# First sums of a graph network: gathers through eight buffers, six in each body, and VectorE's loops placed at the head of a fetch block

## What was changed

Gathered rows go through eight buffers, now a tensor of their own, and take their indices straight from `natd`, with no copy. The first 64 gathers are issued before the first add; after that each body of adds carries six gathers, one or two to a pair. GpSimd's program is unrolled in Python instead of a loop. Five small stores to `e_d` that only advanced a semaphore become increments. A scratch tensor (`uz`) moves to where the gathered rows were. VectorE's first sums run eight bodies a turn, and all of VectorE's loops made by `staged`, and its loop over layers, are made with a placement of their head (`head_slot`) or a hint on the back edge.

```diff
+AHEAD = 8
+RATE = 6
+def fetched(eng, lo, hi, long=False):
+    if eng.engine != mybir.EngineType.DVE:
+        return eng.Fori(lo, hi)
+    if long:
+        return eng.bass.Fori(lo, hi, engines=bass.OrderedEngineSet([eng.engine]), hint_back_edge=True)
+    return eng.bass.Fori(lo, hi, engines=bass.OrderedEngineSet([eng.engine]), head_slot={eng.engine: 0})
...
-    with eng.Fori(0, turns) as j:
+    with fetched(eng, 0, turns) as j:
...
-        G = flags[:, at:at + 4 * ET * F].rearrange("p (w k f) -> p w k f", w=4, k=ET)
+        G = sb("fs_G", [P, AHEAD, ET, F])
...
-        gathered = [v["pool_sem"](f"gathered{w}") for w in range(4)]
+        gathered = [v["pool_sem"](f"gathered{x}") for x in range(AHEAD)]
...
-        uz = sb("pr_uz", [F, NB * (NB + 1) * SROW])
+        at = v["ZEROS"] + PER * NB * F + BLK * NB * 6
+        uz = flags[0:F, at:at + NB * (NB + 1) * SROW]
...
-                sp.dma_start(e_d[l], junk[:].rearrange("p k m c -> p (k m c)")[:, 0:GRP]).then_inc(e_out[l], 16)
-                sp.wait_ge(e_out[l], 16)
+                sp.sem_inc(e_out[l], 16)
...
-            steps = [(4, ready), (0, ready_to_add)]
-            for k in range(0, ET, 2):
-                steps += [(0, add_one(k)), (0, add_one(k + 1)), (4, gather_one(k)), (4, gather_one(k + 1)), (0, landed(k)), (0, landed(k + 1))]
-            staged(pool, BODIES, *steps, (0, all_added), (5, next_idx))
+            def add_two(i, k):
+                for h in (k, k + 1):
+                    pool.indirect_dma_start(out=agg_d, out_offset=bass.IndirectOffsetOnAxis(ap=addi[:, i % 2, h:h + 1], axis=0),
+                                            in_=sums[:, i % 2, h, :], in_offset=None, compute_op=ALU.add).then_inc(one_added[h], 16)
+            def landed(i, k):
+                wait_apart(pool, passed, (one_added[k], 16 * (i + 1)), (one_added[k + 1], 16 * (i + 1)))
+            def gather(lo, hi):
+                for tile in range(lo, min(hi, TILES)):
+                    i, k = divmod(tile, ET)
+                    if k == 0 and i >= AHEAD:
+                        wait_apart(pool, passed, (s["act_in"], i - AHEAD + 1 + CREDIT))
+                    pool.indirect_dma_start(out=G[:, i % AHEAD, k, :], out_offset=None, in_=x,
+                                            in_offset=bass.IndirectOffsetOnAxis(ap=natd[:, tile:tile + 1], axis=0),
+                                            bounds_check=N - 1, oob_is_err=False).then_inc(gathered[i % AHEAD], 16)
+            gather(0, AHEAD * ET)
+            pool.wait_ge(agg_zeroed, 16 * CLEARS)
+            for i in range(BODIES):
+                wait_apart(pool, passed, (s["addrs"], i + 1 + CREDIT), (s["summed"], i + 1 + CREDIT))
+                for k in range(0, ET, 2):
+                    add_two(i, k)
+                    at = AHEAD * ET + RATE * i
+                    gather(at + RATE * k // ET, at + RATE * (k + 2) // ET)
+                    landed(i, k)
+                pool.sem_inc(s["added"], 1)
...
-                dve.wait_ge(gathered[b.w], b.in4(8))
-                norm_stats(nc, dve, t, s, b, G[:, b.w], 0, ET).then_inc(s["stats"], 1)
+                dve.wait_ge(gathered[b.x], b.in8(8))
+                norm_stats(nc, dve, t, s, b, G[:, b.x], 0, ET).then_inc(s["stats"], 1)
...
-            staged(dve, BODIES, (1, front), ..., (1, passed_tiles))
+            staged(dve, BODIES, (1, front), ..., (1, passed_tiles), turn=8)
...
-            with eng.Fori(1, L - 1) as l:
+            with fetched(eng, 1, L - 1, long=True) as l:
```

More of the change, by code:

```diff
@@ L547, in first_sums @@
         E2 = sb("fs_E2", [P, L, GRP])
-        at = v["ZEROS"] + PER * NB * F + BLK * NB * 6
-        G = flags[:, at:at + 4 * ET * F].rearrange("p (w k f) -> p w k f", w=4, k=ET)
+        G = sb("fs_G", [P, AHEAD, ET, F])
         H = sb("fs_H", [P, ET, F])
@@ L560, in first_sums @@
         addi = sb("fs_addi", [P, 2, ET], i32)
-        gi = sb("fs_gi", [P, 4, ET], i32)
         t = norm_tiles(sb, ET, "fs")
@@ L617, in first_sums @@
         body_sems = NORM_SEMS + ("sc_set", "eqs", "cnts", "oks", "firsts", "rels", "addrs", "act_in", "selected", "summed",
-                                 "ea_turned", "eat_set", "copied", "added", "over", "sp_set", "seen0", "seen1") + E_SEMS + tuple(
+                                 "ea_turned", "eat_set", "added", "over", "sp_set", "seen0", "seen1") + E_SEMS + tuple(
                                      f"{k}{r}" for r in range(3) for k in ("search", "hits", "found", "counted"))
@@ L1052, in front_add @@
                 nc.vector.tensor_tensor(addi[:, b.u, :], rel[:], spare[:], ALU.add).then_inc(s["addrs"], 1)
-                dve.wait_ge(gathered[b.w], b.in4(8))
-                norm_stats(nc, dve, t, s, b, G[:, b.w], 0, ET).then_inc(s["stats"], 1)
+                dve.wait_ge(gathered[b.x], b.in8(8))
+                norm_stats(nc, dve, t, s, b, G[:, b.x], 0, ET).then_inc(s["stats"], 1)
                 norm_moments(nc, dve, t, s, b, ET)
-                nc.vector.scalar_tensor_tensor(t["ctr"][:], over(t["tw"][:], F), -0.5, G[:, b.w], ALU.mult, ALU.add).then_inc(s["centred"], 1)
+                nc.vector.scalar_tensor_tensor(t["ctr"][:], over(t["tw"][:], F), -0.5, G[:, b.x], ALU.mult, ALU.add).then_inc(s["centred"], 1)
                 dve.wait_ge(s["centred"], b.now)
@@ L1084, in _ @@
             dve.wait_ge(places_set, 1)
-            staged(dve, BODIES, (1, front), (0, node_stats(0)), (1, front_add), (0, find(0)), (0, find(1)), (0, node_stats(1)), (0, find(2)), (1, passed_tiles))
+            staged(dve, BODIES, (1, front), (0, node_stats(0)), (1, front_add), (0, find(0)), (0, find(1)), (0, node_stats(1)), (0, find(2)), (1, passed_tiles), turn=8)
             dve.wait_ge(s["found2"], BODIES + CREDIT)
```

## What the kernel has to compute

```python
h = maximum(layernorm(x), 0)                       # 100000 x 64
agg = segment_sum(h[src], dst, num_segments=100000)  # 25,000 edges  <- "first sums"
x = x + (relu((agg + h) @ W1 + b1) @ W2 + b2)
h = maximum(layernorm(x), 0)
for l in range(5):                                 # five layers, 25,000 edges each
    m = (leaky(h @ W1[l] + b1[l]) @ W2[l] + b2[l])[src] * edge_mlp_l(edge_attr) * dot_scale[l]
    h = layernorm(h + segment_sum(m, dst) * res_w[l]) * g[l] + b[l]
x = x + h
```

## Where the time went without the edit

| | before |
|---|---|
| time, median of 3 | 3708.52 us (3704.2 to 3714.52) |
| the profiled execution: its time, its span | 3720.06 us, 3718.3 us |
| PE busy | 2457.9 us (66%) |
| VectorE (DVE) busy | 2471.9 us (66%) |
| ScalarE (ACT) busy | 2004.3 us (54%) |
| GpSimd (POOL) busy | 2062.5 us (55%) |
| chain that ended last | DVE 21%, PE 15%, ACT 13%, issue 10%, POOL 4%, DMA 3% |

### Profiler output for the unedited kernel

How to read it: one execution, slowest core, us unless ns; L and a number is a source line. 1 busy time by engine, 2 the same in 40 slices (tenths; PEclk the granted TensorE clock), 3 DMA queues, 4 the chain that set the end, 5 groups by cost and what they waited for, 6 DMA issues and landing times.

```text
span 3718.3 us, 56392 instructions
## 1 busy us (share of the span) xinstructions
PE 2457.9 (66%) x11786; PEld 1312.0 (35%) x11786; DVE 2471.9 (66%) x9881; ACT 2004.3 (54%) x5224; POOL 2062.5 (55%) x2017
## 2 busy tenths in 40 slices
PE   3776777666998366667587775787757775444433
PEld 2433344332443133333244442444434443111111
DVE  3656666665777378878599995989869996322322
ACT  0222222224666388888477884877758785222222
POOL 3477777750000777776255543555355552777776
PEclk9988888878999578888799997999879997555555
DMA  7644454436775233333333332333233332111210
GB/s 285 194 122 116 120 138 120 118 82 200 253 255 197 82 115 117 128 120 113 105 103 121 115 101 89 111 113 121 84 99 121 121 112 98 60 57 59 64 54 22
DMA packets 285728, 446.50 MB, mean 120 GB/s; under 512 B 111955, under 2 KB 122551, under 8 KB 283444
## 3 DMA queue, kind: packets, MB, share of 16 engines
q1 hardware_dynamic: 191480, 374.78, 30.4%
q0 software_dynamic: 80000, 36.56, 6.4%
q10 hardware_dynamic: 14096, 33.75, 2.4%
HBM read 267.98 MB, written 202.86 MB: 127 GB/s over the span
## 4 chain that ended last, share of the span: by engine, by line
DVE 21%; PE 15%; ACT 13%; issue 10%; POOL 4%; DMA 3%; DVEq 0%; POOLq 0%; ACTq 0%; SPq 0%
DVE ly_WT L1964 6%; ACT ly_NS L1787 4%; ACT ly_NS L1779 3%; PE banks L1631 3%; DVE ly_t_st L1918 3%; POOL ly_X L1562 2%; POOL ly_ST L1575 2%; DVE ly_tn_st L1946 2%; PE banks L1706 2%; DMA ly_ST<-st_d,ly_gi 2%; PE bank L1661 2%; DVE ly_WT L1982 2%; ACT ly_ST L1766 1%; PE banks L1638 1%; PE banks L1612 1%
## 5 line engine op out<-in xcount | busy, mean ns | idle before, releaser
L1575 POOL DMA_INDIRECT ly_ST<-st_d,ly_gi x800 | 864.5, 1081 | 586.4 <-issue 306.4
L1562 POOL DMA_INDIRECT ly_X<-x_d,ly_gi x400 | 413.6, 1034 | 127.7 <-issue 127.4
L858 POOL DMA_INDIRECT agg_d<-fs_sums,fs_addi x200 | 330.8, 1654 | 148.6 <-issue 70.1
L1964 DVE TENSOR_REDUCE ly_WT<-ly_SQ 125x10 f32<-125x640 f32 x400 | 325.0, 812 | 119.7 <-ACT ly_SQ L1808 118.6
L1631 PE MATMUL banks<-ly_XT,wcur 64*128 64x512 f32 x500 | 184.0, 821 | 223.1 <-ACT ly_XDT L1744 223.1
L1684 PE MATMUL banks<-rhs,ly_TT 64*125 64x320 f32 x1600 | 329.9, 516 | 0.0
L1612 PE MATMUL banks<-ident,ly_ST 128*128 128x128 f32 x500 | 104.1, 346 | 296.7 <-DMA ly_ST<-st_d,ly_gi 272.5
L1918 DVE BATCH_NORM_STATS2 ly_t_st<-bank 128x6 f32<-128x64 f32 x1000 | 143.1, 215 | 223.2 <-PE bank L1661 223.1
L1808 ACT ACTIVATE ly_SQ<-banks 125x640 f32<-125x640 f32 x400 | 276.8, 693 | 22.9 <-PE banks L1684 19.8
L864 POOL DMA_INDIRECT flags<-in_x_dram,fs_gi x200 | 214.4, 1072 | 69.2 <-issue 50.2
L1779 ACT ACTIVATE ly_NS<-bank,ly_t_nb,ly_t_rs 128x64 f32<-128x64 f32 x800 | 248.7, 443 | 0.0
(11 more groups left out here) (348 smaller groups left out, 6487.0 us busy)
## 6 DMA issues: line engine op xcount, KB each, us to landing
ly_ST<-st_d SPq DMA_DIRECT2D x100, 512.0 KB, 5.7
st_d<-ly_NS SPq DMA_DIRECT2D x77, 512.0 KB, 6.2
e_d<-fs_E SPq DMA_DIRECT2D x125, 256.0 KB
ly_E<-e_d SPq DMA_DIRECT2D x125, 256.0 KB, 8.1
st_d<-ly_NS SPq DMA_DIRECT2D x25, 1024.0 KB, 7.3
out_dram<-ly_ON SPq DMA_DIRECT2D x102, 250.0 KB
agg_d<-flags ACTq DMA_DIRECT2D x16, 1566.5 KB, 30.3
ly_XN<-x_d SPq DMA_DIRECT2D x100, 250.0 KB
```

Of the source, the lines that this page charges most:

```text
L858: pool.indirect_dma_start(out=agg_d, out_offset=bass.IndirectOffsetOnAxis(ap=addi[:, b.u, k:k + 1], axis=0), in_=sums[:, b.u, k, :], in_of ...
L1562: pool.indirect_dma_start(out=X1[:, b.w, k, :], out_offset=None, in_=x1_d, in_offset=bass.IndirectOffsetOnAxis(ap=gi[:, b.w, k:k + 1], axi ...
L1575: pool.indirect_dma_start(out=ST[:, b.w, k, :], out_offset=None, in_=st_rows, in_offset=bass.IndirectOffsetOnAxis(ap=gi[:, b.w, k:k + 1], ...
L1964: nc.vector.tensor_reduce(WT[:, b.u, 2 * q:2 * q + 2, :, 0], SQ[:, q % 2].rearrange("p a (l f) -> p a l f", f=F), AX.X, ALU.add).then_inc( ...
```

## Timing with the edit

Faster: a run takes 0.71% less time than it did.

| | before | after |
|---|---|---|
| time, median of four runs each | 3710.85 us (3704.20 to 3714.52) | 3685.62 us (3679.78 to 3688.84) |
| span of the profiled execution | 3718.3 us | 3677.5 us |
| DMA bytes | 446.50 MB | 445.22 MB |

The ratio is 0.9929, with a 95% interval of 0.9913 to 0.9945: the change is worth 25 us, between 20 and 32.

A forecast was written before the change was run, and what follows sets the result against it. GpSimd's sequence was taken to set the pace of the first sums; 3708.5 us less 28 us there and 9 us from VectorE's loops in layer 0 gave 3671.5 us, predicted as 3672 us, range 3640 to 3702 us.

The forecast's parts named there:

- GpSimd sets the pace of the first sums: First sums: VectorE waits for GpSimd; 21 bodies fall from 28.8 to 27.2 us each, 1.6 us a body, 34 us.
- two fewer gathers would not bring their 2.7 us: First sums: two fewer gathers a body look like 2.7 us, not all counted, since the adds' landing is then waited for.
- VectorE would not take over: First sums: VectorE has some 23.8 us of its own pace under a body, so it should not set the pace.
- The doubt beside it: First sums: the body without gathers that starts at 769.32 us was released by VectorE's addresses.
- The start: Before the first add: 64 early gathers end at about 141 us, 4 us behind the first add of before.
- VectorE's loops would give 9 us in layer 0: Layer 0: back edge has 3.02 us on the chain; six turns at 2 us saved give 12, counted as 9.
- Nothing in the later layers: Layers after layer 0: no gain counted from VectorE's loops.
- The way to a slower time: Slower landings, pairs stay at 7 us, VectorE's moved loops lose 1 us in 24 later-layer turns: 3725 us; slower with 0.05.

## Review

### Why the prediction was right or wrong

The direction and the range held: 3672 us was forecast (3640 to 3702) and 3685.62 us measured, against 3710.85 us of before. The size was off by a third, 37 us forecast and 25 measured. The sum was made of 28 us in the first sums (34 us from shorter bodies, less 4 us at the start and 2 us at the end) and 9 us from VectorE's loops; measured are 33.0 us in the first sums, by the trace, and none from the loops.

The main cause of the gain is that a body of the first sums became shorter, 27.3 us for 28.8: over 21 bodies that is 31.3 us of the 33.0. About 0.9 us of a body is GpSimd's copy of indices with its gap, and about 0.7 us are the two gathers fewer in it. The kernel with the copy gone, but with the old four buffers and eight gathers in each body (the rest as in after), takes 0.9912 (0.9897 to 0.9928) of before's time, as much as the change as a whole (0.9929, 0.9913 to 0.9945). It comes there by another way: its bodies take 27.88 us, but its first add starts at 126.47 us in place of 137.00, since five small stores of the sync engine went.

- **GpSimd sets the pace of the first sums; a body falls from 28.8 to 27.2 us.** Right: 27.28 us. The copy of indices with its gap was put at 1 us a body and measures 0.9 (27.88 us a body with the copy gone and eight gathers kept). That two fewer gathers would not bring their 2.7 us, because the landing of the adds is waited for, held too: with eight gathers in each body in place of six, all else as in after, a body took 27.99 us, so they are worth 0.7 us.
- **VectorE would not take over.** Right: VectorE still waits for GpSimd for 4.4 us in a body, where it was 5.4. The doubt beside it, that a body without gathers had been released by VectorE's addresses, was a misreading. The addresses written at 768.49 us, just before that body's first add at 769.32 us, were those of the next body and had waited for GpSimd themselves; what ended the wait was the landing of the adds.
- **The start: 64 early gathers end at 141 us, 4 us behind the old first add, and the last bodies lose 2 us.** Neither cost came: the first add starts at 137.00 us against 137.70 in before, and the last four bodies are 1.0 us shorter. The gathers take 1.3 us each as I had it, but they start at 51.78 us in place of 57.73, as no copy of indices goes before them. The reasoning missed more. I read the stores that became increments as small and gave them no term. With these five stores replaced alone, the kernel took 0.9964 (0.9954 to 0.9975) of before's time, and the first add started at 126.47 us. The whole change does not have this 10.5 us, since GpSimd goes on with its early gathers until 136.7 us. That is why eight buffers and six gathers, taken together, bring nothing over four and eight: what they give in each body they take back at the start and in the last bodies, which now carry gathers.
- **VectorE's loops would give 9 us in layer 0.** This is the step that failed. I took the 3.02 us at a turn of the loop in layer 0 for something that the placement of the loop's head takes away, in six turns. It stayed: in layer 0 there are 5 such waits with 13.1 us after, and 4 with 10.2 us before. With VectorE's loops changed alone the kernel took 1.0013 (1.0004 to 1.0022) of before's time.
- **Nothing in the later layers.** Right as a number (1323.0 us in layers 1 to 3 against 1323.6), and by luck, as I did not see why. With the code ahead changed, the layers' loops wait where they did not in before: the kernel after with its loops made plainly takes 1.0038 (1.0024 to 1.0051) of before's time, 40 us more than after by the two ratios (0.0109 of 3711 us). In layers 1 to 3 VectorE then waits at the head of every turn, 12 times in all for 42.6 us, against 3 times for 7.6 us in after and never in before. The placement keeps the change from losing more than it gains. With the hint on the loop over layers kept and the placement alone taken away, the time is 1.0043 (1.0028 to 1.0059) of before's, so it is the placement that does it; the hint takes 6.6 us at the turns of the loop over layers (7.3 us before, 0.7 after).
- **The way to a slower time** (every pair of adds stays at its old time, and the moved loops of VectorE fetch worse in the later layers, 1 us in each of 24 turns, 3725 us) named the mechanism of the loops. It costs 3.6 us a turn (42.6 us in 12), and only the placement kept it away. The 24 us on top of 3708.5 us would have been 3732 us and not 3725.

The Trainium skill, page Runtime: NRT & Kernel Launch, section Instruction fetch mechanics, has engines streaming their instructions into a small buffer, fetched ahead in sequence, and says that a taken branch to a page outside the present window makes the sequencer wait for a DMA fetch of it. The traces agree in kind: the waits stand at the turns of the loops and nowhere else in a turn, and the kernel that has 12 of them in layers 1 to 3 also has 97 packets in its instruction queue between 1800 and 3100 us, where before has 36 and after 42. That the same loop had none of them in before, and 3 with its head placed, shows that it is not the taken branch alone, but also where its head lies, that decides.

What stays open. No run has the whole change with the five stores put back. That they add nothing to it is read from the traces: in before ScalarE's first sums were copied at 136.15 us and the first add started at 137.70, in after GpSimd's 64 early gathers end at 136.7 us, so by this reading at most 1 us hangs on the stores there. The kernel with eight buffers and eight gathers in each body ended its first sums 13 us later than after (821.5 us against 808.5), but took the same share of before's time (0.9934 against 0.9929, each within 0.0016), so a single trace says more of a body than of the whole. Between the two profiled executions 40.8 us lie, of which the first sums are 33.0. The part behind the start of layer 4 took 573.2 to 575.6 us in the five kernels whose GpSimd program of the first sums is unrolled, and 578.6 to 578.9 us in the three where it is a loop; no experiment looked for the cause of these 3 to 5 us. The rest is within what traces of the same code spread: layers 1 to 3 took 1314.7 us in before with the five stores taken out, and 1323.6 in before. Where in layer 0 the five waits come from that no placement removed was not looked into either.

### What to carry to other kernels

- A change that makes one engine's program longer or shorter can make the loops behind it wait at their turns. Compare the waits put down to issue at the heads of loops in stages that the change does not touch, before a gain is believed or given up: here they were worth 40 us, more than the change.
- Small stores whose only use is a semaphore are not small where the DMA engines are full: five of them kept the sync engine waiting for 55.7 us before its first loads of edges. Taking them out alone brought 13 us of the time (9 to 17). Count up the semaphore instead.
- Before work is moved ahead of a start, ask what else could start there: GpSimd's 32 more early gathers filled just the 10.5 us that the dropped stores had opened.
- Where a row names another engine as what ended a wait, look at that engine's own row: VectorE's addresses just before an add were those of the next body, and had waited for the same landing.

### What the runs showed of the hardware

- The same loop of VectorE, text for text, waited 0 times, 3 times or 12 times in three layers, for 2.3 to 4.1 us each. Taking away the placement of its head made 3 into 12; between none (before) and 12 the code ahead of it was changed. VectorE's busy time did not change with it (2471.9, 2468.7 and 2468.9 us with 0, 3 and 12 waits); the difference is in waits put down to issue.
- Scatter-adds of GpSimd in pairs took 5.6 us or more a pair with nothing between them (six such pairs inside bodies of after: 5.63 to 6.87 us, median 5.9, mean 6.1), of which the two issues are 3.4 us and most of the rest is the landing of the second. Gathers between them are cheap until that time is filled: in after the first one costs 0.4 us of the pair's mean time (6.50 us) and the second 0.9 us (7.42 us), and not 1.4 us.
